# Eight cores, attention and mixture-of-experts layer: second half of the kernel rewritten, first x block turned on TensorE

## What was changed

- Start: the first 512 rows of x come in four loads, are turned by TensorE and copied by ScalarE, instead of by a turning DMA; the q weights come in two halves, and constants later.
- Second stage: latent scores of 256 tokens and four heads share one PSUM bank (the mask added by a matmul, two heads at a time through block-diagonal keys and values), so softmax steps take 512 columns; gate logits of all 16 heads are one chain of matmuls. The output projection of chunk c-1 is woven between the steps of chunk c. The first layer norm, the turn of its result and the router's logits are done here, tile by tile. Meanwhile the halves of the experts' weights, and the shared down weights, are turned to bfloat16 in DRAM.
- Third stage: shared gate and up for all 2,048 tokens at once; the hidden values go to DRAM. No scatter: a table from (tile, row) to token is made by matmuls over one-hot rows, and each tile gathers its 128 rows. Gate, up and down weights of all experts end up on the chip (192 KB of each partition); experts 11 to 15 are loaded while the first 11 tiles run. The shared down product of all tokens, the gather of the experts' results (six buffers of 2 MB, before two) and the second layer norm come after the tiles.
- The host only lays out weights in another order.

```diff
...
+        def first_turns(lo, hi):
+            for b in range(lo, hi):
+                tt, h = divmod(b, 2)
+                if b < 8 and h == 0:
+                    e.wait_ge(s_x0[tt], 16)
+                if b >= 2:
+                    e.wait_ge(x0_ev, b - 1)
+                src = xown[:, tt, :] if b < 8 else xhalo
+                for j in range(4):
+                    f = 4 * h + j
+                    m = e.transpose(ps_bt[b % 2][:, j * 128:(j + 1) * 128], src[:, f * 128:(f + 1) * 128],
+                                    ident[:])
+                m.then_inc(x0_mm, 1)
...
+        for T in range(16):
+            e.wait_ge(s_xres[T % 2], 16 * (T // 2 + 1))
+            e.tensor_tensor(out=xres[:, T % 2, :], in0=xres[:, T % 2, :], in1=outbrep[:], op=OP.add
+                            ).then_inc(xo, 1)
+            half = slice(3072 * (T % 2), 3072 * (T % 2) + 3072)
+            e.dma_start(out=d["wb_sp"][:, T // 2, half].rearrange("p (a m) -> p a m", m=1024),
+                        in_=d["wx_in"][:, 8 + T // 2, half].rearrange("p (a m) -> p a m", m=1024)
+                        ).then_inc(k.s_wb, 16)
+            if T >= 8:
+                part = slice(2048 * (T - 8), 2048 * (T - 8) + 2048)
+                e.dma_start(out=d["sdb_sp"][:, part].rearrange("p (a m) -> p a m", m=1024),
+                            in_=d["sdw_in"][:, part].rearrange("p (a m) -> p a m", m=1024)
+                            ).then_inc(k.s_sdb, 16)
...
+        for T in range(16):
+            if T in (2, 6):
+                load_local(T // 4 + 2)
+            if T + 2 < 16:
+                e.wait_ge(y0, 2 * (T + 1))
+                load_x(T + 2)
+            e.wait_ge(y1f_ok, T + 1)
+            e.dma_start(out=d["y1_sp"][T], in_=y1f[:, T % 2, :]).then_inc(k.s_y1st[T % 2], 16)
+            e.wait_ge(y1b_ok, T + 1)
+            e.dma_start(out=d["y1b_sp"][T * 128:(T + 1) * 128, :], in_=y1bf[:, T % 2, :]
+                        ).then_inc(k.s_ybst[T % 2], 16)
...
+        def lat_scores(c, p):
+            n = g_sc(c, p)
+            free_gen(n)
+            o = gen[n % 3]
+            mask = t["latmask"][:, 4 * c + 2 * p:4 * c + 2 * p + 2, :].unsqueeze(2).broadcast_to([128, 2, 4, 64])
+            e.matmul(o[:], t["ident"][:], mask, start=True, stop=False)
+            for q in range(2):
+                gq = 4 * c + 2 * p + q
                 for fh in range(2):
-                    L, mb = 2 * gq + fh, fh
-                    for hh in range(2):
-                        free_gen(n + hh)
...
+        for s in range(6):
+            A, B = s < 4, 1 <= s < 5
+            c, T0 = s, 4 * (s - 1)
+            if A:
+                lat_scores(c, 0)
+                lat_scores(c, 1)
+            if s >= 2:
+                turns(T0 - 1)
+            if B:
+                outs(T0)
+            if A:
+                lat_turns(c)
+                lat_values(c)
+            if B:
+                outs(T0 + 1)
+            if s >= 2:
+                logits(T0 - 1)
+            if A:
+                remotes(c, 0, 4)
+            if B:
+                turns(T0)
+            if A:
+                remotes(c, 4, 8)
+            if B:
+                logits(T0)
+            if A:
+                gates(c)
+            if B:
+                outs(T0 + 2)
+            if A:
+                reps(c, 0, 2)
+            if B:
+                turns(T0 + 1)
+            if A:
+                reps(c, 2, 4)
+            if B:
+                outs(T0 + 3)
+                logits(T0 + 1)
+            if A:
+                reps(c, 4, 6)
+            if B:
+                turns(T0 + 2)
+            if A:
+                reps(c, 6, 8)
+            if B:
+                logits(T0 + 2)
...
+        def mixes(c, f0):
+            if f0 == 0:
+                e.wait_ge(gen_act, GEN[g_ro(c, 7)][0])
+                e.wait_ge(s_lre[c % 2], 16 * (c // 2 + 1))
+                if c >= 2:
+                    e.wait_ge(out_mm, 8 * (c - 1))
+            for f in (f0, f0 + 1):
+                e.tensor_tensor(out=d_bf[:, f % 2, :], in0=localre[:, c % 2, f, :], in1=remote[:, f, :],
                                 op=OP.subtract)
-                e.tensor_tensor(out=s_bf[:], in0=localre[:, c % 2, f, :], in1=remote[:, f, :],
...
-        for T in range(16):
-            for kk in range(4):
-                e.indirect_dma_start(out=d["xs_sp"], in_=y1bf[:, T, :],
-                                     out_offset=bass.IndirectOffsetOnAxis(
-                                         ap=t["slotu"][:, kk, T:T + 1], axis=0),
-                                     in_offset=None).then_inc(s_scat, 16)
...
+        def load_view(g, c):
+            x0, x1 = EXPERTS[g]
+            dst = wxs[c][:, 0:15 * 6144].rearrange("p (x m) -> p x m", m=6144)
+            e.dma_start(out=dst[:, x0:x1, 0:512], in_=d["wx_in"][:, x0:x1, 512 * c:512 * c + 512]
+                        ).then_inc(s_wx[g], 16)
+
+        def gather(i):
+            if i >= 3:
+                e.wait_ge(xt_mm, i - 2)
+            e.indirect_dma_start(out=xr[i % 3][:], out_offset=None, in_=d["y1b_sp"],
+                                 in_offset=bass.IndirectOffsetOnAxis(ap=tok[:, i:i + 1], axis=0)
+                                 ).then_inc(s_xr[i % 3], 16)
+
+        for g, n in ((0, 0), (1, 16)):
+            if n:
+                e.wait_ge(su_mm, n)
+            for c in range(12):
+                load_view(g, c)
+        e.wait_ge(tok_ok, 1)
         for i in range(NT):
-            if i >= 4:
-                e.wait_ge(dn_mm, i - 3)
-            e.indirect_dma_start(out=dwb[:, i % 4, :], out_offset=None, in_=d["dwbf_sp"],
-                                 in_offset=bass.IndirectOffsetOnAxis(ap=dwi[:, i:i + 1], axis=0)
-                                 ).then_inc(s_dw[i % 4], 16)
+            gather(i)
+        e.wait_ge(dn_mm, NT)
         e.wait_ge(s_ys[0], 16 * 40)
         e.wait_ge(s_ys[1], 16 * 39)
-        for i, T in enumerate(CORDER):
-            if i >= 2:
-                e.wait_ge(cgf, i - 1)
+        for T in range(16):
+            if T >= NCG:
+                e.wait_ge(cgf, T - NCG + 1)
...
+        for jj in range(8):
+            e.wait_ge(sh, 8 * (jj + 1))
+            e.dma_start(out=d["hs_sp"][:, :, 2 * jj:2 * jj + 2, :].rearrange("t p c x -> p t c x"),
+                        in_=hst[:, jj % 2]).then_inc(s_hst[jj % 2], 16)
+            if jj == 4:
+                e.wait_ge(k.s_wb, 16 * 16)
+                for c in range(12):
+                    load_view(2, c)
+            if jj == 6:
+                e.wait_ge(su_mm, 56)
+                for c in range(12):
+                    load_view(3, c)
...
         for i in range(NT):
-            if i + 4 < NT:
-                load_x(i + 4)
+            if 3 <= i < 11:
+                load_view(4, i + 1)
             if i >= 3:
...
+        def gate_up(n):
+            j, b = divmod(n, 4)
             if n >= 2:
                 e.wait_ge(ssilu, n - 1)
-            j = n % 16
             for c in range(8):
-                m = e.matmul(ps[n % 2][:], sgw[:, c, j * 128:(j + 1) * 128], x(c),
+                m = e.matmul(ps[n % 2][:], gu[:, j, 0, c, :], y1fm[:, c, b * 512:(b + 1) * 512],
                              start=(c == 0), stop=(c == 7))
             m.then_inc(sg_mm, 1)
             if n >= 2:
                 e.wait_ge(sh, n - 1)
             for c in range(8):
-                m = e.matmul(ps[2 + n % 2][:], suw[:, c, j * 128:(j + 1) * 128], x(c),
+                m = e.matmul(ps[2 + n % 2][:], gu[:, j, 1, c, :], y1fm[:, c, b * 512:(b + 1) * 512],
                              start=(c == 0), stop=(c == 7))
             m.then_inc(su_mm, 1)
...
+        def expert_matmul(out, x, i, at, start, stop):
+            off = base[i]
+            m = e.matmul(out, x, wxs[at // 512][:, bass.DynSlice(off, 512)], start=start, stop=stop)
+            e.free_register(e.lower_val(off * 2 + (W0 + 2 * at)))
+            return m
...
+        for T in range(16):
+            e.wait_ge(s_hsr[T % 4], 16 * (T // 4 + 1))
+            if T >= 2:
+                e.wait_ge(y2a, T - 1)
+            for nh in range(2):
+                for c in range(16):
+                    m = e.matmul(psd[T % 2][nh][:], hsr[:, T % 4, c, :], sdw[:, c, nh * 512:(nh + 1) * 512],
+                                 start=(c == 0), stop=(c == 15))
+            m.then_inc(sd_mm, 1)
...
+        def invert(T):
+            if T >= 2:
+                e.wait_ge(inv_mm, T - 1)
+            o = oht[:, T % 2]
+            e.tensor_tensor(out=ohp[:, T % 2], in0=rc[:, 368:496].unsqueeze(1).broadcast_to([128, 4, 128]),
+                            in1=posf[:, :, T:T + 1].broadcast_to([128, 4, 128]), op=OP.is_equal)
+            e.tensor_tensor(out=o[:, :, 0, :], in0=rc[:, 288:288 + NT].unsqueeze(1).broadcast_to([128, 4, NT]),
+                            in1=tilf[:, :, T:T + 1].broadcast_to([128, 4, NT]), op=OP.is_equal)
+            e.drain()
```

(138 more changed lines are left out.)

1353 lines of the change are left out of this document (574 added, 779 removed).

## The program it belongs to

```python
qkv = x @ qkv_w + qkv_b                            # x: (1, 16384, 1024)
local = _local_attention(heads(q), heads(k), heads(v))       # 16 heads of 64
pooled = x.reshape(B, nlat, chunk, D).mean(axis=2)           # 64 latents, all cores need all of x
rq = (x @ rq_w + rq_b)                                       # 4 latent heads of 64
rk, rv = split(pooled @ rkv_w + rkv_b)
lat_out = softmax(mask(rq @ rk.T / 8)) @ rv                  # 16384 x 64 per head
remote = lat_out @ rout_w + rout_b
gate = sigmoid(local @ gl_w + remote_h @ gr_w)
mixed = gate * local + (1.0 - gate) * remote_h
x = layernorm(x + mixed @ out_w + out_b)

shared_out = silu(x @ shared_gate_w.T) * (x @ shared_up_w.T) @ shared_down_w.T
topk_idx, w, _ = _route(x, router_w, correction_bias)        # 4 of 16, out of 2 of 4 groups
h = silu(x @ gate_w[e]) * (x @ up_w[e])                      # for the chosen experts e
routed = sum_e w[e] * (h @ down_w[e])
x = layernorm(x + shared_out + routed)
```

## Baseline

| what | us |
|---|---|
| time, median of 3 runs | 1938.77 |
| profiled execution, its own time | 1930.58 |
| span of its slowest core (core 1) | 1929.0 |
| spans of the eight cores | 1895.9 to 1929.0 |
| PE busy | 1227.9 (64%) |
| DVE, ACT, POOL busy | 772.3, 571.9, 307.0 |
| moved by DMA | 357.31 MB, mean 185 GB/s |

### Profiler output for the unedited kernel

One profiled execution on the slowest core, in us unless ns is written; L12 is line 12 of the kernel. 1 busy time (PEld: TensorE's weight loads), 2 busy tenths in 40 slices (PEclk: granted clock), 3 DMA queues, 4 the chain that ended last, 5 costly groups with the idle time before them and its releaser, 6 DMA issues.

```text
span 1929.0 us, 25510 instructions; the slowest of 8 cores (1895.9 to 1929.0 us)
## 1 busy us (share of the span) xinstructions
PE 1227.9 (64%) x6631; PEld 528.3 (27%) x6631; DVE 772.3 (40%) x1836; ACT 571.9 (30%) x1409; POOL 307.0 (16%) x341
## 2 busy tenths in 40 slices
PE   0658999986134353535368716607999999557877
PEld 0323444443011111111234302303443434123332
DVE  3115767678133252525445401102332333126764
ACT  0205554646130213130352000003444444102432
POOL 1011111110500000000000472111222222113230
PEclk9978999999556575757699957858999999878888
DMA  9959999860799996111638759998999999977762
GB/s 159 143 76 152 113 139 111 136 110 2 216 274 239 178 139 137 42 47 50 239 104 194 254 214 164 219 141 252 307 310 304 311 307 290 289 262 240 249 206 90
DMA packets 180867, 357.31 MB, mean 185 GB/s; under 512 B 38848, under 2 KB 90624, under 8 KB 179072
## 3 DMA queue, kind: packets, MB, share of 16 engines
q0 software_dynamic: 95488, 178.43, 47.2%
q1 hardware_dynamic: 83808, 156.54, 25.5%
q10 hardware_dynamic: 1440, 20.71, 3.5%
HBM read 314.89 MB, written 131.33 MB: 231 GB/s over the span
## 4 chain that ended last, share of the span: by engine, by line
PE 23%; issue 10%; DVE 5%; POOL 4%; DMA 4%; DVEq 2%; SPq 2%; ACT 2%; ACTq 0%; another core or an unknown queue 0%; POOLq 0%
PE ps L1287 10%; PE ps L1315 4%; POOL xs_sp L1057 3%; PE ps L1231 2%; PE ps L1218 2%; PE tr L1267 2%; SPq L1142 2%; PE ps L1224 2%; DVEq L1682 1%; DMA cg<-ys_sp,slotu 1%; DVE acc L1678 1%; DVE hs L1478 1%; POOL wexp L1064 1%; DMA wexp<-up_w 1%; DVEq L1454 1%
## 5 line engine op out<-in xcount | busy, mean ns | idle before, releaser
L1287 PE MATMUL ps<-wexp,xT 128*128 x632 | 199.1, 380 | 73.7 <-DMA wexp<-up_w 67.5
L1218 PE MATMUL ps<-y1fm,sgw 128*128 128x512 bf16 x512 | 136.5, 415 | 61.9 <-issue 19.7
L1224 PE MATMUL ps<-y1fm,suw 128*128 128x512 bf16 x512 | 130.5, 401 | 60.9 <-issue 33.9
L432 ACT ACTIVATE p_b<-ps_sc,mn_sb 128x256 bf16<-128x256 f32 x256 | 119.0, 470 | 151.9 <-DVE mn_sb L516 151.9
L279 PE MATMUL ps_pr<-xfm,qkvw 128*128 128x512 bf16 x512 | 123.4, 390 | 62.5 <-DMA xfm<-xown 62.5
L1649 DVE TENSOR_TENSOR h<-sg,ps 128x256 bf16<-128x256 bf16 x79 | 33.3, 421 | 290.2 <-ACT sg L1422 290.2
L1231 PE MATMUL ps<-sdw,hs 128*128 128x512 bf16 x512 | 118.9, 398 | 32.4 <-DVE hs L1478 32.4
L1478 DVE TENSOR_TENSOR hs<-sgs,ps 128x512 bf16<-128x512 bf16 x64 | 43.7, 687 | 204.9 <-remote 84.9
L1084 POOL DMA_INDIRECT dwb<-dwbf_sp,dwi x79 | 74.1, 938 | 269.8 <-PE ps L1315 268.7
L516 DVE TENSOR_REDUCE mn_sb<-ps_sc 128x2 f32<-128x512 f32 x128 | 87.9, 687 | 70.3 <-PE ps_sc L326 68.6
L1287 PEld LDWEIGHTS ps<-wexp,xT 128*128 128x128 bf16 x632 | 60.6, 96 | 194.8 <-issue 191.0
(11 more groups left out here) (204 smaller groups left out, 1958.9 us busy)
## 6 DMA issues: line engine op xcount, KB each, us to landing
ys_sp<-yb SPq DMA_DIRECT2D x79, 512.0 KB
ring<-x_all POOLq DMA_DIRECT2D x64, 512.0 KB, 9.0
xr<-xs_sp SPq DMA_DIRECT2D x79, 256.0 KB
xs_sp<-zero ACTq DMA_DIRECT2D x9, 2048.0 KB, 49.0
xres<-x_own SPq DMA_DIRECT2D x16, 512.0 KB, 34.1
dwbf_sp<-down_w POOLq DMA_DIRECT2D x16, 512.0 KB, 196.6
y_sp<-y0b SPq DMA_DIRECT2D x16, 512.0 KB, 7.2
y0t<-y_sp SPq DMA_DIRECT2D x16, 512.0 KB, 12.7
```

Source lines behind the costliest of these rows:

```text
L432: a = e.activation(out=p_b[:, G % 2, hh * 256:(hh + 1) * 256], in_=ps_sc[G % 2][:, hh * 256:(hh + 1) * 256], func=AF.Exp, bias=mn_sb[:, G ...
L1218: m = e.matmul(ps[n % 2][:], sgw[:, c, j * 128:(j + 1) * 128], x(c), start=(c == 0), stop=(c == 7))
L1224: m = e.matmul(ps[2 + n % 2][:], suw[:, c, j * 128:(j + 1) * 128], x(c), start=(c == 0), stop=(c == 7))
L1287: m = e.matmul(ps[i % 2][:], xT[:, i % 2, c, :], flat[:, bass.DynSlice(o, 512)], start=(c == 0), stop=(c == 7))
```

## Forecast, written ahead of the run

It took short steps in turn, then half the shared part, scatter and weight loads, then TensorE in the tiles as bounds; 20 + 120 + 130 - 10 + 98 = 358 us less gave 1580 us, range 1490 to 1700.

## Timing with the edit

Change in run time: -19.9%.

The kernel takes 1549.74 us (median of 9 runs) against 1940.68 us for the kernel before in the same comparisons: a ratio of 0.8007, 95% interval 0.7971 to 0.8042, or about 391 us less. In some runs of either kernel the cores of one die show a lower clock and the time is longer (1660.61 and 1664.45 us for this one, 1976.95 and 2004.87 us for the kernel before), and the ratios here compare the other runs alone.

What follows compares the result with a forecast made beforehand.

Steps and rivals of the forecast that it cites:

- Start, 20 us less: Kernel start: about 20 us less before the first projection.
- Second stage, 120 us less: Second stage with norm and turns: weaving fills PE's gaps, 70 MB at 250 GB/s bound it, 400 us become 280.
- Shared part up to the first tile, 130 us less: Shared gate and up: 223 us of matmuls plus 27 for routing and table, 250 in place of 380.
- Tiles, 10 us more: Tile loop: stays at 4.3 us a tile, fewer bytes don't shorten it; waiting for experts 11 to 15 adds 10 us.
- Last part, 98 us less: After the last tile: 57 MB at some 310 GB/s take about 185 us, before some 283.
- The slow side: Tiles at 8 us, second stage 400 us, shared part 330 us: kernel ends at 2070 us; chance of slower 0.02.

## Looking back

### Why the prediction was right on the whole, and where a step was wrong

**The main cause.** The forecast was 358 us less, and a time of 1580 us; 1549.7 were measured against 1940.7, 391 less. The time fell because work that TensorE used to wait for now runs beside its matmuls. PE does the same 6,631 matmuls and is busy for 1173 us where it was 1228, but the span around them went from 1929 to 1548 us: of 381 us, 326 are time in which PE did nothing. The largest part that a run has priced is the load of the experts' weights beside the shared gate and up product: with the loads, and the row gathers behind them in the same queue, held back to its end the kernel took 1653.8 us, 104 more, and PE stood still for 115 us. In the kernel before PE stood still for these weights for 60 to 122 us, depending on the core. Two more parts were priced: three register sums ahead of each gate/up matmul put back, 70 us, and the second stage's old order put back, 41 us. These prices were taken one at a time, and the one for the sums is too high, as said below; they are not terms of a sum.

**Start, 20 us less: right in sum by luck.** The forecast was 20 us less before the first projection. That comes 42 us earlier (20.1 us instead of 62.5), twice as much, but the latent part begins at 473.7 us instead of 494.4, which is 20.7. The trace shows where the rest is lost: the projections that begin at 100.7 us before begin at 76.3 now, only 24 us earlier, and from there on the lead stays (the last of the stage starts at 398.5 us instead of 422.6). Between 20 and 76 us PE waits 17.6 us for the q, k and v weights and runs at a granted clock of 0.85, where it was 1.00 from 62 to 100 us before.

**Second stage, 120 us less: the size was right, the reason wrong.** It went from 436 to 322 us; the forecast had 400 become 280, counted from 530 us, while the stage begins at 494. The prediction got there by bytes: 70 MB at 250 GB/s would be 280 us. The trace has 190 and 159 GB/s in its two windows, 53 MB in all. With the casts of weights issued at its end, and 41 MB moved in it, the stage took 313 to 335 us on the eight cores, against 313 to 327: no less. What bounds it is still the chain of short steps between engines: in its last 280 us PE is busy for 148, at a granted clock of 0.69, and waits 97 us for the layer norm's results. Two things shortened it. With the old order put back and the wide steps kept it took 379 us on the slowest core and 367 in the median of the cores, against 322 and 321: so weaving the output projection between the next chunk's steps is worth 46 to 57 us. The rest of the gain, 57 to 65 us, is left to the wide latent steps and the other changes of the stage, net of the layer norm, the turns and the router that moved in; that split was not tested. Latent scores to remote matmuls are 14 to 18 us for a chunk with the wide steps and were 40 to 65.

**Shared part up to the first tile, 130 us less.** Measured 143 (380 to 237). The forecast took 223 us for 128 groups of eight matmuls at 1.74 us and 27 for routing. The chain has 1.73 us without a break, in 101 us of which PE is busy for all 101 at a clock of 1.00, and routing and the inverse table cost about 16 us in all (237 less 221). The 143 us are a wait ended more than work made faster: PE is busy for 232 us in this piece, where it was 197 of 380 before. The Trainium skill, TensorE: Matmul & The Clock Gate, section "Wait — 56ns, not 53.3ns?", gives 215.7 ns from start to start for 512 columns at 2.4 GHz. The trace agrees: 1.73 us by eight is 216 ns.

**Tiles, 10 us more: this step failed.** The prediction said that TensorE binds the tiles at 4.3 us each, since its matmuls had nearly no idle time ahead of them, and that fewer bytes and weights on the chip would not shorten that. The steady pace is 3.42 us. A busy PE was not a PE at its peak: eight gate/up matmuls took 2.2 to 2.6 us before and take 1.73 now, at a clock of 1.00 and 0.99. The Trainium skill says in Perfetto Trace Analysis, section "Identifying the Most-Contended Engine", that matmul busy share is no good measure of how near TensorE is to its limit, and that the busy share of weight loads is one. The trace agrees: in the steady tiles PE is busy for 187 of 200 us before and 190 of 195 after, which tells little, but PEld for 80 of 200 against 99 of 195, which tells of the faster pace. Two causes were separated. Before, TensorE's queue did up to three register sums ahead of each gate/up matmul, at 32 to 42 ns each, to form the address of the expert's weights; the change does one. In all that is 23 sums a tile before and 13 now. With two more put to each gate/up matmul of the changed kernel, 29 a tile, a tile took 4.63 us and the kernel 1619.5 us, 70 more. And the gathers of down weights cost 0.28 us a tile: the kernel before without most of them went from 4.27 to 3.99 us a tile and ran 27 us shorter. As an estimate, 16 sums for 1.21 us are 0.76 us for the ten that the change took out; with 0.28 that is 1.04 us where 0.85 was gained. So the two causes cover the gain, but how it divides between them is not exact.

**Why the tiles still gave only 15 us.** At the steady pace 79 tiles would gain 67 us (79 times 0.85). Most is given back at both ends. The first 59 us do 249 matmuls, some 11 tiles at 5.2 us each, which is 20 us more than at the steady pace: the chain there is stores of results (13 and 7 us) and expert weights still to come (10 us), with DMA at up to 333 GB/s and a share of 0.98. The last 75 us do 241 matmuls, 11 tiles at 6.8 us, which is 37 us more than at the steady pace: the chain is stores of results of 7 to 22 us. The forecast had 10 us for this and nothing for the end. Moving the loads for the last part behind the tiles made the tiles 15 us shorter on the slowest core and 24 in the median of the cores, but the last part grew by 31 us on the slowest, and the kernel took 1566.1 us, 16 more (ratio to before 0.8045, 0.7975 to 0.8115, which overlaps with that of the changed kernel).

**Last part, 98 us less.** Measured 88 (278 to 190.5). The estimate of 185 us from 57 MB at 310 GB/s was near: DMA moves 281 to 319 GB/s there, and in the chain DVE's sums stand behind the gathers. Part of the gain is work that moved ahead of the tiles: PE is busy for 129 us here, where it was 189.

**The slow side** (tiles at 8 us each, for the down weights kept on the chip and row gathers three deep) did not come up: a steady tile takes 3.42 us, and PE waited only 8 us in all for gathered rows.

### What to carry to other kernels

Read a loop's pace from the time between its starts and from the busy share of weight loads, not from matmul busy time: a PE that is 94% busy can still have a fifth of its time to give. When a matmul's address is computed at run time, count the register instructions between two matmuls in TensorE's own queue; give each fixed offset a view of its own, so that one sum is left. Free the space for the next stage's weights early enough that their load falls beside a stage that PE fills: that was the most that a run priced here, 104 us. And look at what stands behind a large transfer in the same queue: with the casts of weights issued late, a table of 64 KB behind them held PE up for 68 us.

### What the runs showed of the hardware

- Register sums in TensorE's queue took 32 to 42 ns each. Sixteen more in a tile (0.6 us at 36 ns) lengthened it by about 1.2 us: the eight gate/up matmuls took 2.4 us instead of 1.73, and the gaps behind them grew (0.43 us instead of 0.11 from the turns to the down matmuls, 1.07 instead of 0.86 from these to the next turns).
- A TensorE loop that hardly waits for DMA still ran faster with less of it: 307 against 198 GB/s went with 4.27 against 3.99 us a tile, both at a clock of 1.00. Whether it is the traffic or the gathers' issue on GpSimd was not separated.
- A stage at a DMA share of 0.79 and 53 MB was not bound by DMA: at a share of 0.50 over most of it, and 41 MB, it was no shorter.
